# Transposing the quantised inner FFN rows by DMA as int16, with widening on VectorE, in a gated attention and FFN block

## The edit

Tiles 0 to 5 of the quantised hidden rows are now written as int16 by GpSimd. A transposing DMA, issued by SyncE, moves each tile of 128x1024 int16 from SBUF to SBUF (`q2T16`), and VectorE widens it to bf16. Tiles 6 and 7 go into buffers of their own as int16, are transposed by TensorE as eight 16-bit blocks (two 32-bit blocks before) and are copied by ScalarE. `w2` is quantised as int16 and transposed in eight 16-bit blocks for each half as well. The order of the instructions of VectorE, ScalarE and TensorE is adapted. SyncE issues the six transposes ahead of all eight stores.

```diff
-        q2 = sb("q2", [P, HBUF, H], I8)
+        q2 = sb("q2", [P, HBUF, H], I16)
+        q2T16 = sb("q2T16", [P, HBUF, HT, P], I16)
+        q2_end = sb("q2_end", [P, NT - MOVED, H], I16)        # MOVED = 6
...
+            def move_q2(t):                                    # SyncE
+                sp.wait_ge(q2_ok, t + 1)
+                if t >= HBUF:
+                    sp.wait_ge(q2T_ok, t - HBUF + 1)
+                sp.dma_start_transpose(q2T16[:, t % HBUF, :, :], q2[:, t % HBUF, :]).then_inc(q2_moved[t], 16)
...
+            for t in range(MOVED):
+                move_q2(t)
+            for t in range(NT):
+                store(t)
...
             def quant2(t):                                     # GpSimd
                 pool.wait_ge(qscale2_ok, t + 1)
                 if t >= HBUF:
-                    pool.wait_ge(q2_tr, t - HBUF + 1)
+                    pool.wait_ge(q2_moved[t - HBUF], 16)
...
             gelu(4)                                            # ScalarE
-            copy_q2T(0)
             copy_q1T(3)
             gelu(5)
-            copy_q2T(1)
             gelu(6)
-            copy_q2T(2)
             gelu(7)
-            copy_q2T(3)
-            copy_q2T(4)
-            copy_q2T(5)
-            copy_q2T(6)
-            copy_q2T(7)
+            copy_q2T_end(6)
+            copy_q2T_end(7)
...
+            def widen_q2T(t):                                  # VectorE
+                dve.wait_ge(q2_moved[t], 16)
+                if t >= HBUF:
+                    dve.wait_ge(ffn_mm, t - HBUF + 1)
+                dve.tensor_copy(q2T[:, t % HBUF, :], q2T16[:, t % HBUF, :, :].rearrange("p j r -> p (j r)"))\
+                    .then_inc(q2T_ok, 1)
...
             quant2_scales(1)
             quant2_scales(2)
+            widen_q2T(0)
             hidden_absmax(3)
+            widen_q2T(1)
             hidden_absmax(4)
+            quant2_scales(3)
             add_ffn(0)
-            quant2_scales(3)
+            widen_q2T(2)
             hidden_absmax(5)
             quant2_scales(4)
+            widen_q2T(3)
+            add_ffn(1)
+            hidden_absmax(6)
             quant2_scales(5)
-            hidden_absmax(6)
-            add_ffn(1)
             quant2_scales(6)
+            widen_q2T(4)
+            add_ffn(2)
             hidden_absmax(7)
-            add_ffn(2)
             quant2_scales(7)
             quant2_last()
+            widen_q2T(5)
             add_ffn(3)
...
             hidden(5)                                          # TensorE
-            transpose_q2(0)
             pe.wait_ge(w2T_ok, 2)
             transpose_q1(3)
             pe.wait_ge(q2T_ok, 1)
             ffn_out(0)
             pe.wait_ge(q1T_ok, 4)
-            transpose_q2(1)
             pe.wait_ge(gelu_ok, 5)
             hidden(6)
             pe.wait_ge(y_ok, 1)
-            transpose_q2(2)
             pe.wait_ge(gelu_ok, 6)
             hidden(7)
             pe.wait_ge(q2T_ok, 2)
             ffn_out(1)
...
             pe.wait_ge(gelu_ok, 8)
-            transpose_q2(6)
+            transpose_q2_end(6)
             pe.wait_ge(y_ok, 3)
             ffn_out(4)
-            pe.wait_ge(q2T_ok, 6)
-            transpose_q2(7)
+            transpose_q2_end(7)
             ffn_out(5)
             pe.wait_ge(y_ok, 5)
             ffn_out(6)
-            pe.wait_ge(q2T_ok, 8)
             ffn_out(7)
```

More of the change, by code:

```diff
@@ L36 @@
 I16 = mybir.dt.int16
-I8 = mybir.dt.int8
 ALU = mybir.AluOpType
@@ L60, in gated_block @@
     EBUF = 4
+    MOVED = 6
     WARM = 8
@@ L129, in gated_block @@
         w1q = sb("w1q", [P, HT, D], I16)
-        w2q = sb("w2q", [P, KD, H], I8)
+        w2q = sb("w2q", [P, KD, H], I16)
         w1T = sb("w1T", [P, KD, H], BF16)
@@ L148, in halves @@
             return ap.bitcast(I16)
-        def quarters(ap):
-            return ap.bitcast(I8).rearrange("p (g r i) -> p g i r", i=4, r=P)
         x_in = [sem(f"x_in{b}") for b in range(B)]
@@ L232, in gated_block @@
         q2_ok = sem("q2_ok")
+        q2_end_ok = sem("q2_end_ok")
         q2_last_ok = sem("q2_last_ok")
+        q2_moved = [sem(f"q2_moved{t}") for t in range(MOVED)]
+        q2T_end_ok = sem("q2T_end_ok")
         q2_tr = sem("q2_tr")
@@ L277, in _, with store @@
             load_c(3)
-            for t in range(NT):
+            def move_q2(t):
[3 more added lines that the diff above has]
+                sp.dma_start_transpose(q2T16[:, t % HBUF, :, :], q2[:, t % HBUF, :]).then_inc(q2_moved[t], 16)
+            def store(t):
                 b, i = t // RT, t % RT
@@ L373, in quant2, with quant2_end @@
                 if t >= HBUF:
-                    pool.wait_ge(q2_tr, t - HBUF + 1)
+                    pool.wait_ge(q2_moved[t - HBUF], 16)
                 pool.tensor_scalar(q2[:, t % HBUF, :], h[:, t % HBUF, :], qscale2[:, t:t + 1], 1.0,
                                    ALU.mult, ALU.mult).then_inc(q2_ok, 1)
+            def quant2_end(t):
+                pool.wait_ge(qscale2_ok, t + 1)
+                pool.tensor_scalar(q2_end[:, t - MOVED, :], h[:, t % HBUF, :], qscale2[:, t:t + 1], 1.0,
+                                   ALU.mult, ALU.mult).then_inc(q2_end_ok, 1)
             ln1_rstd(0)
@@ L440, in _ @@
             quant2(5)
-            quant2(6)
+            quant2_end(6)
             descale_ffn(4)
@@ L508, in copy_w2T @@
                 act.wait_ge(w2_tr, c + 1)
-                act.activation(w2T[:, :, P * c:P * (c + 1)].rearrange("p (g i) n -> p g i n", i=4),
-                               quarters(psum[:, W2_BANK[c], 0:H // 4]), ACT.Sign).then_inc(w2T_ok, 1)
+                act.activation(w2T[:, :, P * c:P * (c + 1)],
+                               halves(psum[:, W2_BANK[c], :]).rearrange("p (j n) -> p j n", j=HT), ACT.Sign).then_inc(w2T_ok, 1)
             def copy_q1T(b):
@@ L525, in gelu, with copy_q2T_end @@
                                scale=descale1[:, t:t + 1]).then_inc(gelu_ok, 1)
[L527 to L532, removed]
+            def copy_q2T_end(t):
+                act.wait_ge(q2_tr, t - MOVED + 1)
+                act.wait_ge(ffn_mm, t - HBUF + 1)
+                act.activation(q2T[:, t % HBUF, :], halves(psum[:, Q2_BANK[t], :]), ACT.Copy).then_inc(q2T_end_ok, 1)
             act.dma_start(gates[:, 0:1], g_xattn.partition_broadcast(P)).then_inc(g_in, 16)
@@ L716, in quant2_last @@
                 dve.wait_ge(qscale2_ok, t + 1)
-                dve.wait_ge(q2_tr, t - HBUF + 1)
-                dve.tensor_scalar(q2[:, t % HBUF, :], h[:, t % HBUF, :], qscale2[:, t:t + 1], None, ALU.mult)\
+                dve.tensor_scalar(q2_end[:, t - MOVED, :], h[:, t % HBUF, :], qscale2[:, t:t + 1], None, ALU.mult)\
                     .then_inc(q2_last_ok, 1)
+            def widen_q2T(t):
[4 more added lines that the diff above has]
+                    .then_inc(q2T_ok, 1)
             def add_ffn(t):
@@ L932, in transpose_w2 @@
                 pe.wait_ge(w2q_ok, c + 1)
-                for g in range(H // (4 * P)):
-                    last = pe.transpose(psum[:, W2_BANK[c], g * P:(g + 1) * P],
-                                        w2q[:, c, 4 * P * g:4 * P * (g + 1)].bitcast(F32), ident[:, :])
+                dst = psum[:, W2_BANK[c], :].bitcast(F16)
+                for j in range(HT):
+                    last = pe.transpose(dst[:, j * P:(j + 1) * P],
+                                        w2q[:, c, j * P:(j + 1) * P].bitcast(F16), ident16[:, :])
                 last.then_inc(w2_tr, 1)
@@ L952, in hidden, with transpose_q2_end @@
                 last.then_inc(hidden_mm, 1)
-            def transpose_q2(t):
+            def transpose_q2_end(t):
                 if t == NT - 1:
@@ L957, in transpose_q2 @@
                 else:
[L958 to L961, removed]
+                    pe.wait_ge(q2_end_ok, 1)
+                dst = psum[:, Q2_BANK[t], :].bitcast(F16)
+                for j in range(HT):
+                    last = pe.transpose(dst[:, j * P:(j + 1) * P],
+                                        q2_end[:, t - MOVED, j * P:(j + 1) * P].bitcast(F16), ident16[:, :])
                 last.then_inc(q2_tr, 1)
             def ffn_out(t):
-                pe.wait_ge(q2T_ok, t + 1)
+                if t < MOVED:
+                    pe.wait_ge(q2T_ok, t + 1)
+                else:
+                    pe.wait_ge(q2T_end_ok, t - MOVED + 1)
                 pe.wait_ge(w2T_ok, 2)
@@ L1103, in _ @@
             ffn_out(1)
-            transpose_q2(3)
             pe.wait_ge(q2T_ok, 3)
             ffn_out(2)
-            transpose_q2(4)
             pe.wait_ge(y_ok, 2)
-            transpose_q2(5)
             pe.wait_ge(q2T_ok, 4)
```

## What the kernel has to compute

```python
def activation_quant(x):
    scale = 127.0 / jnp.clip(jnp.max(jnp.abs(x), axis=-1, keepdims=True), EPS, None)
    return jnp.clip(jnp.round(x * scale), -128.0, 127.0) / scale
def weight_quant(w):
    scale = 1.0 / jnp.clip(jnp.mean(jnp.abs(w)), EPS, None)
    return jnp.clip(jnp.round(w * scale), -1.0, 1.0) / scale
def bitlinear(x, w):                      # x (4,256,D_in), w (D_out,D_in)
    return jnp.einsum('bsd,hd->bsh', activation_quant(x), weight_quant(w))

x = x + tanh(g_xattn) * attention(layernorm(x), ctx, mask)
h = gelu(bitlinear(layernorm(x), w1))     # 256 -> 1024
x = x + tanh(g_ffn) * bitlinear(h, w2)    # 1024 -> 256
```

## Baseline

| what | us |
|---|---|
| time, median of 3 runs (66.45 to 66.76) | 66.6 |
| span of the profiled execution (runs of the same kernel without the profiler are those above) | 64.7 |
| TensorE matmuls busy | 55.8 (86%) |
| VectorE busy | 52.3 (81%) |
| ScalarE busy | 50.4 (78%) |
| GpSimd busy | 45.0 (70%) |
| chain that ended last, share of the span: TensorE, ScalarE, VectorE, DMA | 43%, 25%, 11%, 8% |

### Profiler output for the unedited kernel

The page is one execution under the profiler, slowest core; times in us unless marked ns, Lnnn a source line. Parts: engine busy times, 40 slices in busy tenths (PEclk is TensorE's granted clock), DMA queues, the critical chain, the costliest instruction groups (busy, mean ns, idle before and its releaser), DMA issues.

```text
span 64.7 us, 1260 instructions
## 1 busy us (share of the span) xinstructions
PE 55.8 (86%) x382; PEld 43.2 (67%) x384; DVE 52.3 (81%) x141; ACT 50.4 (78%) x75; POOL 45.0 (70%) x89
## 2 busy tenths in 40 slices
PE   2982769889999999999999999999894699989930
PEld 1312568568699998889999898873432557769810
DVE  3033796899995999999998799979899999998440
ACT  0701899999999699789964368998999999999400
POOL 4005198898808699899269988795989999994000
PEclk9999999999999999999999999999999999999999
DMA  0389999999910000000000000000000001022442
GB/s 0 129 166 349 410 374 359 394 408 407 369 41 0 0 15 0 0 0 0 0 5 0 0 10 5 0 0 0 0 0 0 0 22 60 10 81 81 162 162 81
DMA packets 4198, 6.63 MB, mean 103 GB/s; under 512 B 608, under 2 KB 2656, under 8 KB 4192
## 3 DMA queue, kind: packets, MB, share of 16 engines
q1 hardware_dynamic: 3904, 6.55, 28.5%
q10 hardware_dynamic: 288, 0.00, 0.2%
HBM read 5.51 MB, written 1.05 MB: 101 GB/s over the span
## 4 chain that ended last, share of the span: by engine, by line
PE 43%; ACT 25%; DVE 11%; DMA 8%; issue 7%; SPq 1%; ACTq 0%
ACT h L524 9%; DMA c_sb<-in_ctx_dram 8%; PE psum L968 7%; PE psum L907 6%; PE psum L901 5%; PE psum L895 5%; PE psum L886 4%; ACT q2T L531 4%; ACT c_hi L469 3%; PE psum L865 3%; ACT cT_hi L461 3%; PE psum L950 3%; ACT mask_bias L474 2%; PE psum L872 2%; PE psum L879 2%
## 5 line engine op out<-in xcount | busy, mean ns | idle before, releaser
L311 POOL TENSOR_TENSOR c_lo<-c_sb,c_hi 128x1024 fp32r<-128x1024 f32 x4 | 9.6, 2396 | 3.3 <-ACT c_hi L469 3.3
L702 DVE TENSOR_REDUCE absmax<-h 128x1 f32<-128x1024 f32 x8 | 9.5, 1205 | 0.1
L524 ACT ACTIVATE h<-psum,descale 128x1024 f32<-128x1024 f32 x8 | 8.8, 1118 | 0.3 <-PE psum L950 0.3
L968 PE MATMUL psum<-w2T,q2T 128*128 128x256 bf16 x64 | 8.0, 272 | 0.8 <-ACT q2T L531 0.7
L950 PE MATMUL psum<-w1T,q1T 128*128 128x512 bf16 x30 | 7.8, 380 | 0.4 <-ACT h L524 0.2
L375 POOL TENSOR_SCALAR q<-h,qscale 128x1024 int8<-128x1024 f32 x7 | 7.8, 1124 | 0.2
L531 ACT ACTIVATE q2T<-psum 128x1024 bf16<-128x1024 int8 x8 | 7.8, 1049 | 0.0
L968 PEld LDWEIGHTS psum<-w2T,q2T 128*128 128x128 bf16 x64 | 6.0, 97 | 2.2 <-ACT q2T L531 1.3
L484 ACT ACTIVATE E<-E,neg_max 128x512 f32<-128x512 f32 x8 | 5.8, 725 | 1.5 <-DVE neg_max L623 1.5
L491 ACT ACTIVATE ET_hi<-psum 128x512 fp32r<-128x512 f32 x8 | 4.8, 601 | 2.5 <-PE psum L886 2.5
L635 DVE TENSOR_TENSOR cT_lo<-psum,cT_hi 128x512 fp32r<-128x512 f32 x8 | 5.4, 685 | 0.5 <-ACT cT_hi L461 0.5
(11 more groups left out here) (83 smaller groups left out, 144.6 us busy)
## 6 DMA issues: line engine op xcount, KB each, us to landing
w_sb<-in_L_ffn_w_dram SPq DMA_DIRECT2D x2, 1024.0 KB, 9.8
c_sb<-in_ctx_dram SPq DMA_DIRECT2D x3, 512.0 KB, 8.7
x_sb<-in_x_dram SPq DMA_DIRECT2D x4, 256.0 KB, 7.0
out_dram<-x1c SPq DMA_DIRECT2D x8, 128.0 KB, 1.7
c_sb<-in_ctx_dram SPq DMA_DIRECT2D x2, 256.0 KB, 4.9
mask_sb<-in_mask_BxS_bk_dram SPq DMA_DIRECT2D x1, 256.0 KB, 6.3
gates<-in_g_xattn_dram ACTq DMA_DIRECT2D x1, 0.5 KB, 3.7
gates<-in_g_ffn_dram ACTq DMA_DIRECT2D x1, 0.5 KB, 4.9
```

Source lines behind the costliest of these rows:

```text
L311: pool.tensor_tensor(c_lo[:, b % 2, :, :], c_sb[:, b, :, :], c_hi[:, b % 2, :, :].bitcast(F32), ALU.subtract).then_inc(c_lo_ok, 1)
L524: act.activation(h[:, t % HBUF, :], psum[:, n:n + 2, :].rearrange("p a n -> p (a n)"), ACT.Gelu, scale=descale1[:, t:t + 1]).then_inc(gelu ...
L702: dve.tensor_reduce(absmax2[:, t:t + 1], h[:, t % HBUF, :], AX.X, ALU.max, apply_absolute_value=True).then_inc(absmax2_ok, 1)
L968: last = pe.matmul(psum[:, FFN_BANK[t], 0:D], q2T[:, t % HBUF, j * P:(j + 1) * P], w2T[:, j, :], start=(j == 0), stop=(j == HT - 1))
```

## Expected

VectorE, working in order, was taken to delay the last quantising by 7 us through widenings and waits, with the last matmuls ending at 69.9 instead of 62.0. Sum: 66.6 + 7.6, about 74.2 us, range 69.5 to 78.5.

## Measured

New time over old: 1.116, so slower.

| | before | after |
|---|---|---|
| time, us, median | 66.53 (66.20 to 66.76, 4 runs) | 74.44 (73.82 to 75.49, 4 runs) |
| ratio to before, 95% interval | | 1.116 (1.107 to 1.125) |
| span of the profiled execution | 64.7 | 72.1 |
| VectorE busy | 52.3 | 56.3 |
| ScalarE busy | 50.4 | 45.6 |

The change costs 7.9 us by the medians and 7.7 by the ratio. The chip has a slower state, and in it fell one of the four executions after (75.49 us, in the median but not in the ratio) and the profiled ones of the second and fourth experiment (1.3 to 3.3 us longer than the others), whose traces so serve for places more than for durations. The profiled execution after is the one of 73.99 us. The stretch that was full on three engines is now 16.5 us long and full on none.

A forecast was written before the change was run, and what follows sets the result against it.

The forecast's parts named there:

- Main cause: On VectorE, ahead of the last tile's quantising: widenings and waits for transfers make that quantising end 7 us later.
- The waits: VectorE, in order, holds up the next maximum until a transfer lands: 2.1, 0.6 and 1.7 us for tiles 0, 1, 3.
- The transfer: Transposing 256 KB by DMA taken as 3 us; with 2 us the kernel takes about 71, with 4 about 78.
- The widening: VectorE's int16 to bf16 copy from SBUF, estimated at 0.5 us; five ahead of the last quantising, 2.5 us.
- The path to the end: Tile 5's transfer and widening end near 67.2 us, then three tiles of matmuls at 0.9 each, until 69.9.
- ScalarE's relief: Six ScalarE copies of 1.05 us go, unusable: a Gelu waits for the quantising four tiles earlier, which waits for VectorE.
- TensorE's clock: TensorE was to stay at its full clock, or near it.
- The other side: Transfers within 1.7 us and widenings of 0.3 hide in VectorE's gaps, last copy 1 us earlier: about 65.9 us; faster 5%.

The follow-up runs named there:

- second: The changed kernel with transfers still made, but VectorE widens the rows as they lie, untransposed, without waiting for the transfers; 72.16 us, ratio 1.080.
- fourth experiment: The changed kernel with bf16 rows, six tiles unrounded, VectorE neither widening nor waiting for transfers, only TensorE waiting for them; 68.88 us, ratio 1.032.

## Afterwards

### Why the prediction was right

Forecast were 74.2 us, in a range of 69.5 to 78.5; measured were 74.44.

**Main cause, confirmed.** The kernel became slower because VectorE now stands for the transfers and widens the rows, and both delay the last tile's quantising, which starts 7.4 us later: 3.8 us of waiting and 3.7 us of widening lie ahead of it, and everything behind it takes as long as before. That was the prediction's mechanism: VectorE works in order, paces Gelu and quantising by its maxima and scales, and stands for each transfer ahead of the next maximum. With both the waits and the widenings taken off VectorE, and the transfers kept, the kernel took 68.9 us, so 5.6 of the 7.9 us arise there. With VectorE made to wait for the transfers but widen nothing it took 74.9 us, as much as the full change. The waits are thus worth 6.0 us in that pair, of which about 1.7 us came by way of a lower TensorE clock in the tail. The Trainium skill, in "DMA: Bandwidth & Descriptors", section "Rules for kernel authors", says to issue a DMA early, compute, and wait on its semaphore late. The trace agrees: here the wait stands early, and for tile 0 VectorE stood 1.92 us ahead of a maximum that does not need the transfer.

**The waits.** Forecast: 2.1, 0.6 and 1.7 us for tiles 0, 1 and 3, none for tile 4. Measured: 1.92, 0.28, 1.16 and 0.40; 3.8 in sum against 4.4.

**The transfer.** Estimated at 3 us from stores of 128 KB at 1.7 and loads of 256 KB at 4.9; measured 2.8. That it came so near was in part luck: the two rows lie far to either side, and between 2 and 4 us the forecast moved from 71 to 78.

**The widening.** Estimated at 0.5 us each, 2.5 for the five ahead of the last quantising; measured 3.7. A widening alone takes 0.42 us, better than the estimate. Three of the five met a GpSimd quantising and took 0.80, 1.21 and 0.84 us. The prediction had no term for this collision. About half of the error of 1.2 us is made up by waits that were 0.6 us shorter than forecast, so that the sum at the last quantising (7 us, measured 7.4) is right partly because errors offset.

**The path to the end.** After the last quantising the prediction had the last matmuls wait for tile 5's transfer and widening, at 67.2 us. They did not: tile 5 was widened at once, without a wait, at 66.0 to 66.4, and the last 24 matmuls waited for the last tile's quantising and its transposes on TensorE, until 66.8. The step from there was also added up loosely: matmuls that end at 69.9 instead of 62.0 are 7.9 us later, and the sum has 7.6. They ended at 69.4, 7.4 us later.

**Work and waits do not add as costs.** With the waits away and the work kept the kernel took 72.2 us, with the work away and the waits kept 74.9, with both away 68.9, with both there 74.4. So the waits cost 2.3 us beside the work and 6.0 without it, and the work 3.3 us without the waits. Less work ahead of a wait makes the wait longer, and of the time won ahead of the last tile a part was lost behind it, to slower matmuls and to tile 6's rows, which GpSimd finished only as the last quantising started.

**ScalarE's relief.** That it cannot be used was right: ScalarE lost six copies of 1.05 us and then stood 4.6 us ahead of its last two Gelus.

**TensorE's clock.** "At its full clock, or near it" was wrong: the granted clock was 0.50 from 54 to 60 us, which is the lower level of 1.2 GHz, after TensorE had stood 2.0 us for tile 0's widening. It did no harm in the changed kernel: with idle matmuls that kept it at full there, tile 4's quantising came only 0.06 us earlier. From 66.1 us on, where matmuls end the chain, it was full.

**What was left out.** int16 rows alone, transposed by TensorE, cost 0.8 us (1.2%, interval 0.7 to 1.7%), which the sum had at nothing. With bf16 rows and neither waits nor widenings on VectorE 2.2 us were left. That kernel still has the new order of instructions and the int16 `w2` and last two tiles, and its TensorE stands 1.2 us for tile 0's transfer ahead of the hidden product of tile 6. How the 2.2 us divide among these was not tested. In the full change little of them shows: VectorE comes to the stretch 0.25 us late, and the rest of the 7.4 us at the last quantising are its waits and widenings.

**The other side.** A kernel faster than before asked for transfers within 1.7 us and widenings of 0.3 us; neither was seen (2.7 us and 0.41 us were the least).

### What to carry to other kernels

Before a transfer's result is picked up on the engine that paces a loop, place the pick-up behind as much of that engine's independent work as the transfer lasts: 2.8 us here, more than two maxima of 1.2. Otherwise what is left of its latency goes into the loop, here 1.92, 0.28, 1.16 and 0.40 us for four of six tiles. A kernel with later pick-ups was not run. An engine relieved off the pacing loop gave nothing back: six copies fewer on ScalarE bought only idle time. And price a VectorE copy beside what GpSimd does at that moment, not alone.

### What the runs showed of the hardware

**A VectorE copy and a GpSimd quantising wait for each other.** In the changed kernel the three slow widenings end at 52.44, 57.18 and 63.42 us, and the GpSimd quantisings that they met at 52.16, 56.90 and 63.14: each 0.28 us after. The one at 55.97 began 0.19 us after its GpSimd neighbour and took 1.21 us in place of 0.42. It can fall on the other side: where idle matmuls were added, the copy at 64.07 began 0.07 us after the quantising and took 0.43 us, and the quantising took 1.40 in place of 1.12. The Trainium skill, in "SBUF — State Buffer", section "SBUF: two separate sides", describes a port pair that VectorE's two-port modes and GpSimd hold one at a time for a whole instruction. The trace agrees that one of the two waits in full; which took the pair first is not to be read from the recorded starts. The maxima, which also read SBUF, took 1.20 to 1.21 us beside GpSimd or not.

**The transposing DMA.** 256 KB of two-byte values from SBUF to SBUF landed 2.7 to 2.8 us after issue in the four kernels without idle matmuls, at about 290 GB/s while moving.

**Late transfers.** In two kernels with idle matmuls in TensorE's gaps (the changed one, and the one whose VectorE waits but widens nothing) tile 3's transfer took 4.8 and 3.7 us. The rows show a DMA packet of the instruction queue near its start (between 58 and 59 us in the first, between 57 and 58 in the second), and none between 56 and 62 us in the changed kernel. Neither the packet nor the idle matmuls were tested as the cause.

**The clock.** A fall to 0.50 showed in different places in different kernels. Where the matmuls ended the chain it cost 1.7 us, in the kernel whose VectorE waits but widens nothing; in the middle of the changed kernel it cost nothing.
